# A graph kernel's edge loop: slab copies one group later, double-buffered routing lists, and slab products behind the next group's attribute product

## The chip, the cores and the metric

One NeuronCore of a Trainium2 chip runs the whole program. The metric is the device time of one execution in microseconds (us), lower is better; the kernel before takes 4524.32 us, the median of three runs (4523.6 to 4534.13).

## The reference

The inputs are 6250 nodes with 96 features each, 206250 edges sorted by destination (100000 random ones, their reverses, and a self loop for each node), and 32 attributes for every edge. Two blocks follow one another, each with a layer norm and a relu in front and a residual sum behind:

```python
def _egnn_conv(x, src, dst, edge_attr, W_msg, W_edge, W_root, b):
    msg = x[src] @ W_msg + edge_attr @ W_edge
    agg = jax.ops.segment_max(msg, dst, num_segments=x.shape[0])
    agg = jnp.where(jnp.isneginf(agg), 0.0, agg)
    return agg + x @ W_root + b
c1 = leaky_relu(_egnn_conv(X,  ..., W1_msg, W1_edge, W1_root, b1))
c2 = leaky_relu(_egnn_conv(c1, ..., W2_msg, W2_edge, W2_root, b2))
# second block, twice, with a relu between
agg = segment_sum(x[src], dst) / maximum(deg, 1)
h = x @ W_self + agg @ W_neigh + b
```

So each of the two max convolutions needs, for every edge, the product row of its source node (a gather of 206250 rows), plus the product of its attributes with a small weight, and then a maximum over the edges of a destination. The two mean convolutions need only sums over neighbours.

## The kernel before, in words

The edges, padded to 206848, are laid out so that each of the 128 partitions holds a run of 1616 consecutive edges. The edge loop walks along that run in 101 turns. A turn has four groups (g = 0 to 3), a group has four chunks of 128 edges, one edge per partition. There are two passes of this edge loop, one per max convolution (c = 0 and 1); the mean convolutions multiply the features by a dense adjacency matrix in slabs (`slabs` in DRAM, 50 of them), and those slabs are made on the side while the two edge loops run.

Work of one group, by engine:

- GpSimd (POOL) issues four indirect DMAs that gather the rows of 512 source nodes into `rows` (`gather_group`, L605 to L613). It waits for the indices staged by ScalarE (`stage_indices`, L894) and for VectorE to have used the buffer of the turn before (`added`).
- TensorE (PE) multiplies the attributes (`attr_product`, L1147, the matmul at L1153) one group ahead, and makes one window of an adjacency slab (`window`, L1209, four matmuls at L1215).
- VectorE (DVE) adds the gathered rows to the attribute product (L1475), then for each chunk makes one one-hot tile `win_key` for the window (L1468) and one step of the running maximum (L1484).
- ScalarE (ACT) makes the other one-hot tile in two instructions, `lo_offs` (L885, four activations) and `lo_hots` (L892), stages the gather indices for the next turn (L897), and copies the finished window from PSUM into `new_slab` (`copy_slab`, L899 to L907).

The windows belong to the turn before (`window(i - 1, c, g)`). Two PSUM banks take the windows by turns, and `win_lo` and `win_key` have two buffers each, so a window waits for the copy of the window two before it, and a one-hot tile for the window two before. Sixteen windows, from four turns (the quarters 0 to 3), fill one slab; ScalarE then stores it (`store_slab`, L962, a DMA of 1568 KB), and the first copy of the next slab, in quarter 0 at g = 0, waits until that store has landed (L903, L904).

In the routed turns (turns 21 to 100 of pass 0, 1 to 100 of pass 1, 180 in all, as a hardware loop of four turns per iteration) the rows of group 3 are not gathered by DMA. TensorE makes them: `collect` (L1158, matmuls at L1163, blocks 0 to 5, two blocks in each of the groups 1 to 3) multiplies a one-hot matrix with the node table; ScalarE copies each block out of PSUM (`copy_gone`, L918, two PSUM banks by turns); `spread` (L1167, 72 matmuls at L1174, in group 0 of the next turn) multiplies the blocks to the edges. VectorE writes the one-hot matrices from a list (`route`) between its steps (`next_hots`, L1528). So a routed turn issues 12 gathers, and its order on TensorE is, group by group, attribute product, then spread or two collects, then the window. On ScalarE it is `lo_offs`, `stage_indices`, `lo_hots`, two `copy_gone`, `copy_slab`. All these are written out by hand and tied by semaphores; there is no planner.

The turns 1 to 20 of pass 0 are unrolled and carry one-time work at their head: turning keys (turns 1 to 7), finding ends, slots and routes (8 to 12), and in turns 12 to 18 making the lists. Each of those turns makes up to four quads (`quads_at`, 26 in all, each for four turns of edges): VectorE writes 16 one-hot tiles `rank_hot` (`find_rank_hots`, L1639), TensorE multiplies them (`list_rels`, L1291, L1300), ScalarE copies the result to `rel_rows` (L1008), and the sync engine (SP) stores it (L464). There is one `rank_hot` buffer and one `rel_rows` buffer, so each quad waits for the products, and for the store, of the quad before. Turn 19 waits for all stores before it starts on the table (L1010, L468).

## Time and profile before

| what | value |
|---|---|
| median of three runs | 4524.32 us |
| profiled execution | 4520.58 us |
| its span, first to last instruction | 4518.8 us |
| mean granted TensorE clock | 0.902 |
| PE, DVE, ACT, POOL busy | 3770.2, 3127.6, 2390.3, 2643.6 us |
| edge loop, pass 0: unrolled turns | about 150 to 604 us |
| routed turns, pass 0 and pass 1 | about 604 to 1960 and 2085 to 3780 us |

### The profile page before, as it was taken

What the parts mean: (1) busy time and instruction counts of PE and PEld (TensorE: products, weight loads), DVE (VectorE), ACT (ScalarE), POOL (GpSimd) and SP (SyncE); (2) the same over time, 40 slices, a digit from 0 to 9 for tenths busy, and PEclk for the clock granted to TensorE, in tenths of its full rate; (3) what the DMA queues carried; (4) which work ended last, traced back from release to release, by engine and by line L of the source; (5) the groups of instructions that cost most, each with busy time, mean ns of one, the idle gap of its engine ahead of it and who ended that gap; (6) DMA issues with size and microseconds to landing.
All of it is one profiled execution on the core that took longest, in us unless ns stands there. A gap on an engine that the chain in (4) does not pass through costs nothing.

```text
span 4518.8 us, 116545 instructions
## 1 busy us (share of the span) xinstructions
PE 3770.2 (83%) x32992; PEld 2767.5 (61%) x32992; DVE 3127.6 (69%) x10974; ACT 2390.3 (53%) x6898; POOL 2643.6 (59%) x2692
## 2 busy tenths in 40 slices
PE   5544578898898898867889889889889885999999
PEld 5212256666666666655666666666666664777777
DVE  4877678888888888837888888888888885311111
ACT  3443466666666666635666666666666665100000
POOL 5675566776677676756667677767767665100000
PEclk9567689999999999968999999999999996899999
DMA  4333344444444444434444444444444443666676
GB/s 129 93 97 102 89 118 141 150 139 133 148 141 139 143 149 132 142 94 122 148 148 129 144 145 135 143 149 130 143 148 137 136 149 96 223 237 240 253 277 221
DMA packets 222414, 670.06 MB, mean 148 GB/s; under 512 B 77571, under 2 KB 83986, under 8 KB 202866
## 3 DMA queue, kind: packets, MB, share of 16 engines
q1 hardware_dynamic: 123462, 451.80, 29.5%
q0 software_dynamic: 84992, 132.32, 13.5%
q10 hardware_dynamic: 13612, 82.69, 4.4%
q14 instruction: 300, 2.46, 0.2%
q8 instruction: 48, 0.79, 0.1%
HBM read 419.69 MB, written 246.90 MB: 148 GB/s over the span
## 4 chain that ended last, share of the span: by engine, by line
PE 51%; DMA 15%; issue 11%; DVE 9%; POOL 7%; ACT 5%; DVEq 1%; ACTq 1%; SPq 0%; POOLq 0%
PE psum L1163 13%; PE psum L1094 13%; PE psum L1215 10%; DMA slabs<-new_slab 10%; PE psum L1153 7%; PE psum L1174 6%; POOL rows L611 5%; DMA rows<-table,idx 4%; ACT lo_off L885 2%; POOL agg L681 2%; DVE scanned L1484 2%; DVE win_key L1468 2%; PE psum L1070 2%; DVE rank_hot L1645 1%; ACT win_lo L892 1%
## 5 line engine op out<-in xcount | busy, mean ns | idle before, releaser
L611 POOL DMA_INDIRECT rows<-table,idx x2512 | 2476.1, 986 | 1133.7 <-issue 738.9
L1215 PE MATMUL psum<-win_key,win_lo 128*128 128x392 bf16 x3200 | 728.9, 354 | 474.1 <-ACT win_lo L892 263.3
L1468 DVE TENSOR_SCALAR win_key<-iota_k,keyT 128x392 bf16<-128x392 f16 x3200 | 1061.6, 332 | 25.9 <-PE psum L1215 21.7
L885 ACT ACTIVATE lo_off<-iota_k,loT 128x128 f16<-128x128 f16 x3200 | 1021.2, 392 | 45.6 <-issue 45.0
L1484 DVE SCALAR_TENSOR_TENSOR scanned<-scanned,maskf,psum 128x96 f32<-128x96 f32 x3232 | 986.3, 305 | 5.2
L906 ACT CAST new_slab<-psum 128x392 bf16<-128x392 f32 x800 | 388.2, 485 | 1009.0 <-PE psum L1215 690.6
L1215 PEld LDWEIGHTS psum<-win_key,win_lo 128*128 128x128 bf16 x3200 | 287.8, 102 | 774.0 <-ACT win_lo L892 316.4
L1475 DVE TENSOR_TENSOR psum<-rows,psum 128x384 f32<-128x384 f32 x628 | 350.3, 558 | 536.0 <-PE psum L1153 247.3
L1153 PE MATMUL psum<-w_edge,attr 128*128 128x384 f32 x1620 | 670.7, 517 | 11.7 <-DMA attr<-in_attr_s_dram 10.7
L1163 PE MATMUL psum<-tparts,xs 128*128 128x288 bf16 x4410 | 649.7, 306 | 0.0
L1163 PE MATMUL psum<-tparts,hot_odd 128*128 128x288 bf16 x4508 | 600.0, 287 | 12.5 <-issue 12.5
L1174 PEld LDWEIGHTS psum<-gone,xs 128*128 128x128 bf16 x12960 | 570.7, 98 | 64.3 <-issue 40.4
L1094 PE MATMUL psum<-hparts,slab 128*128 128x288 bf16 x4804 | 595.7, 288 | 0.7 <-ACT root L802 0.7
L1163 PEld LDWEIGHTS psum<-tparts,xs 128*128 128x128 bf16 x4410 | 461.9, 105 | 213.7 <-issue 55.4
L1174 PE MATMUL psum<-gone,xs 128*128 128x96 bf16 x12960 | 580.2, 206 | 0.0
L1163 PEld LDWEIGHTS psum<-tparts,hot_odd 128*128 128x128 bf16 x4508 | 442.4, 98 | 190.0 <-issue 54.1
L1094 PEld LDWEIGHTS psum<-hparts,slab 128*128 128x128 bf16 x4804 | 472.4, 98 | 122.0 <-ACT root L802 1.0
L892 ACT ACTIVATE win_lo<-lo_off 128x512 bf16<-128x512 f16 x800 | 503.9, 630 | 5.7
L921 ACT CAST gone<-psum 128x288 bf16<-128x288 f32 x1092 | 406.9, 390 | 68.0 <-PE psum L1163 45.8
L1382 DVE TENSOR_REDUCE agg<-psum 128x96 f32<-128x288 f32 x100 | 45.6, 457 | 547.4 <-PE psum L1094 547.4
L1524 DVE TENSOR_SCALAR xs<-route,node_f 128x512 bf16<-128x512 f16 x1092 | 384.3, 353 | 0.0
L1153 PEld LDWEIGHTS psum<-w_edge,attr 128*128 128x128 f32 x1620 | 310.3, 202 | 112.2 <-issue 20.8
(182 smaller groups left out, 1983.6 us busy)
## 6 DMA issues: line engine op xcount, KB each, us to landing
slab<-slabs SPq DMA_DIRECT2D x100, 1568.0 KB, 6.6
scanned_rows<-scanned SPq DMA_DIRECT2D x202, 768.0 KB
slabs<-new_slab ACTq DMA_DIRECT2D x50, 1568.0 KB
route<-routes SPq DMA_DIRECT2D x186, 320.0 KB
attr<-in_attr_s_dram SPq DMA_DIRECT2D x204, 256.0 KB
rows<-table,idx POOLq DMA_INDIRECT x2512, 2.5
table<-msg SPq DMA_DIRECT2D x20, 240.0 KB
out_dram<-xs ACTq DMA_DIRECT2D x9, 240.0 KB
```

Of the source, the lines that this page charges most:

```text
L611: pool.indirect_dma_start(rows[:, g, k, :], None, table, bass.IndirectOffsetOnAxis(ap=idx[:, g, k:k + 1], axis=0)).then_inc(landed(c, g)[0 ...
L885: last = nc.scalar.activation(lo_off[:, r, :], iota_k[:, 0:P], ACT.Abs, bias=loT[:, ds(at + r, 1)], scale=-1.0)
L892: nc.scalar.activation(win_lo[:, w % 2, :, :], lo_off[:, :, :], ACT.Relu, bias=1.0, scale=-1.0).then_inc(los_hot, 1)
L906: nc.scalar.copy(new_slab[:, :, node:node + WIN], ps_win[g % 2][:, 0:KEYS].rearrange("p (k d) -> p k d", d=WIN)).then_inc(wins_copied, 1)
L921: nc.scalar.copy(gone[:, s, :], ps_gone[s % 2]).then_inc(gone_copied, 1)
L1094: last = nc.tensor.matmul(ps_win[s % 2][:, 0:PARTS * D], slab[:, s % SLABS, k, :], hparts[q][:, k, :], start=k == 0, stop=done and k == en ...
L1153: ins = nc.tensor.matmul(ps_e[g], attr[:, par, g * P:(g + 1) * P], w_edge[c][:, :, :].rearrange("p k d -> p (k d)"), start=True, stop=not ...
L1163: last = nc.tensor.matmul(ps_gone[s % 2], hot1[par][:, at:at + P], tparts[:, s * TPB + t, :], start=t == 0, stop=t == (LAST_TPB if s == BL ...
L1174: last = nc.tensor.matmul(ps_e[PEG][:, k * D:(k + 1) * D], hot2[:, s, k * P:(k + 1) * P], gone[:, s, j * D:(j + 1) * D], start=False, stop ...
L1215: last = nc.tensor.matmul(ps_win[w % 2][:, 0:KEYS], win_lo[:, w % 2, r, :], win_key[:, w % 2, r, :], start=r == 0, stop=r == WCH - 1)
L1468: return nc.vector.tensor_scalar(win_key[:, w % 2, r, :], iota_k[:, 1:], keyT[:, ds(at, 1)], None, ALU.is_equal)
L1484: nc.vector.scalar_tensor_tensor(scanned[:, par, s, :], before, m, ps_e[g][:, k * D:(k + 1) * D], ALU.add, ALU.max).then_inc(stepped, 1)
```

## The change

It has three parts.

1. `copy_last_window` on ScalarE copies the window of the group before, after this group's `lo_hots`; in a routed group it stands ahead of the two `copy_gone`. Quarter 0 has no copy at g = 0, and its g = 1 copies window 0. The last group of quarter 3 flushes: it also copies its own window, before the slab is stored. This holds for the unrolled turns too.
2. `last_window` on TensorE, in the routed turns only, makes the window of the group before, behind the attribute product of this group and ahead of its collects or spread. Quarter 3 makes its last window at its end.
3. The lists: `rank_hot` has two buffers, `rel_rows` has room for four quads (all of a turn), and SP stores them with one DMA at the head of the next turn instead of one for each quad.

```diff
-                rank_hot = sb("rank_hot", [P, 4 * CPG, P], fp16, routing)
+                rank_hot = sb("rank_hot", [P, 2, 4 * CPG, P], fp16, routing)
-                rel_rows = sb("rel_rows", [BLOCKS, 4, P], fp16, routing)
+                rel_rows = sb("rel_rows", [BLOCKS, 4 * QUADS_PER, P], fp16, routing)
+            def store_rels(us):
+                sp.wait_ge(rels_copied, us[-1] + 1)
+                of = range(us[0] * 4, min(us[-1] * 4 + 4, TURNS))
+                skip = 1 if of[0] == 0 else 0
+                sp.dma_start(routes[of[0] + skip - 1:of[-1], 0:SLOTS].rearrange("i (s r) -> s i r", s=BLOCKS),
+                             rel_rows[:, skip:len(of), :]).then_inc(rels_stored, 16)
...
-                    for u in quads_at(i):
-                        sp.wait_ge(rels_copied, u + 1)
...
+                    if quads_at(i - 1):
+                        store_rels(quads_at(i - 1))
                     if i == SPLIT_AT:
                         sp.wait_ge(routes_stored, 48)
-                        sp.wait_ge(rels_stored, 16 * QUADS)
+                        sp.wait_ge(rels_stored, 16 * len(QUAD_BREAKS))
...
+            def copy_last_window(i, c, g, quarter, flush=True):
+                if g > 0:
+                    copy_slab(i, c, g - 1, quarter)
+                elif quarter > 0:
+                    copy_slab(i - 1, c, GPI - 1, quarter - 1)
+                if flush and (quarter, g) == (3, GPI - 1):
+                    copy_slab(i, c, g, quarter)
...
                     lo_hots(i - 1, c, g)
                     if g > 0:
+                        copy_last_window(i, c, g, quarter, False)
                         copy_gone(i + 1, c, 2 * g - 2)
                         copy_gone(i + 1, c, 2 * g - 1)
-                    copy_slab(i, c, g, quarter)
+                        if (quarter, g) == (3, GPI - 1):
+                            copy_slab(i, c, g, quarter)
+                    else:
+                        copy_last_window(i, c, g, quarter)
...
-                        if u > 0:
-                            act.wait_ge(rels_stored, 16 * u)
+                        if u >= QUADS_PER:
+                            act.wait_ge(rels_stored, 16 * (u // QUADS_PER))
...
+            def last_window(i, c, g, quarter):
+                if g > 0:
+                    window(i - 1, c, g - 1)
+                elif quarter > 0:
+                    window(i - 2, c, GPI - 1)
...
                     if g == 0:
+                        last_window(i, c, g, quarter)
                         attr_product(i, c, PEG, par, pairs, more=True)
                         spread(i, c)
                         pe.wait_ge(hot1_made, hot1_no(i + 1, c))
                     else:
+                        last_window(i, c, g, quarter)
                         collect(i + 1, c, 2 * g - 2, 1 - par)
                         collect(i + 1, c, 2 * g - 1, 1 - par)
-                    window(i - 1, c, g)
+                if quarter == 3:
+                    window(i - 1, c, GPI - 1)
...
-                if u >= 1:
-                    dve.wait_ge(rels_made, u)
+                if u >= 2:
+                    dve.wait_ge(rels_made, u - 1)
```

## Rows read from the trace of the kernel before

**Rows 1.** The page's busy time by engine.
```profile
PE 3770.2 (83%) x32992; PEld 2767.5 (61%) x32992; DVE 3127.6 (69%) x10974; ACT 2390.3 (53%) x6898; POOL 2643.6 (59%) x2692
```

**Rows 2.** Waits in 2300 to 3700 us: engine, line, releaser: total us, times, longest.
```profile
ACT new_slab L906 <- DMA slabs<-new_slab: 149.5, 20, 8.9
...
PE psum L1215 <- ACT win_lo L892: 117.9, 39, 7.0
```

**Rows 3.** Groups of instructions on POOL, same stretch: busy us, mean ns, idle before.
```profile
L611 POOL DMA_INDIRECT rows<-table,idx x996 | 981.0, 985 | 419.7 <-issue 291.8 <-ACT idx L897 90.7 <-DVE psum L1475 36.0
```

**Rows 4.** Timeline of PE: start, us, engine, line, operands, count, idle before.
```profile
2418.76 3.22 PE L1174 MATMUL psum<-gone,xs 128*128 128x96 bf16 x72
...
2431.60 0.84 PE L1215 MATMUL psum<-win_key,win_lo 128*128 128x392 bf16 x2 [5.43 <-ACT win_lo L892]
...
2441.60 3.22 PE L1174 MATMUL psum<-gone,xs 128*128 128x96 bf16 x72
...
2451.16 0.84 PE L1215 MATMUL psum<-win_key,win_lo 128*128 128x392 bf16 x4 [0.45 <-ACT win_lo L892]
...
2486.42 0.76 PE L1174 MATMUL psum<-gone,xs 128*128 128x96 bf16 x14
```

**Rows 5.** Timeline of ACT across the slab store of quarter 3.
```profile
2418.32 0.34 ACTq L965 DMA_DIRECT2D slabs<-new_slab  x1
...
2420.51 0.63 ACT L892 ACTIVATE win_lo<-lo_off 128x512 bf16<-128x512 f16 x1
...
2429.23 0.48 ACT L906 CAST new_slab<-psum 128x392 bf16<-128x392 f32 x1 [8.09 <-DMA slabs<-new_slab]
...
2430.79 0.18 ACT L897 COPY idx<-src_i 128x4 int32 x1
```

**Rows 6.** Timeline of POOL across the same store.
```profile
2426.13 0.94 POOL L611 DMA_INDIRECT rows<-table,idx  x1 [0.30 <-issue]
2431.85 1.00 POOL L611 DMA_INDIRECT rows<-table,idx  x1 [4.78 <-ACT idx L897]
```

**Rows 7.** Windows: PE, PEld, DVE, ACT, POOL busy, PEclk, DMA share, GB/s.
```profile
2430.00:2432.00 2.00, 0.40 (x2) 0.22 (x3) 2.00 (x10) 2.00 (x8) 0.15 (x1) 0.50 0.00 0
```

**Rows 8.** Who waited for the slab stores (L965), whole span: us, times.
```profile
  ACT new_slab L906: 315.7, 43
```

**Rows 9.** The idle time before rank_hot (L1645): us, times.
```profile
  PE psum L1300: 33.4, 18
```

**Rows 10.** Timeline of DVE in an unrolled turn with four quads.
```profile
448.74 2.74 DVE L1645 TENSOR_SCALAR rank_hot<-iota_k,rank_f 128x128 f16<-128x128 f16 x16 [1.71 <-PE psum L1300]
...
463.94 0.56 DVE L1475 TENSOR_TENSOR psum<-rows,psum 128x384 f32<-128x384 f32 x1 [1.35 <-PE psum L1153]
...
471.58 0.56 DVE L1475 TENSOR_TENSOR psum<-rows,psum 128x384 f32<-128x384 f32 x1 [1.47 <-PE psum L1153]
```

**Rows 11.** Timeline of ACT in the unrolled turn before that one.
```profile
441.18 0.48 ACT L906 CAST new_slab<-psum 128x392 bf16<-128x392 f32 x1 [0.96 <-PE psum L1215]
...
442.87 0.63 ACT L892 ACTIVATE win_lo<-lo_off 128x512 bf16<-128x512 f16 x1
444.46 0.48 ACT L906 CAST new_slab<-psum 128x392 bf16<-128x392 f32 x1 [0.96 <-PE psum L1215]
```

**Rows 12.** Timeline of POOL in an unrolled turn with four quads.
```profile
495.97 0.94 POOL L611 DMA_INDIRECT rows<-table,idx  x1 [11.30 <-DVE psum L1475]
```

**Rows 13.** Timeline of DVE across the store of rows 5: groups 1 and 2.
```profile
2422.98 0.55 DVE L1475 TENSOR_TENSOR psum<-rows,psum 128x384 f32<-128x384 f32 x1
...
2429.03 0.56 DVE L1475 TENSOR_TENSOR psum<-rows,psum 128x384 f32<-128x384 f32 x1 [1.33 <-DMA rows<-table,idx]
```

**Rows 14.** Timeline of PE in the unrolled turn with four quads.
```profile
455.69 1.87 PE L1300 MATMUL psum<-rank_hot,block_rel 128*6 128x128 f16 x16 [3.10 <-DVE rank_hot L1645]
```

**Rows 15.** Timeline of ACT: copies of the lists that waited for a store.
```profile
371.81 0.57 ACT L1008 CAST rel_rows<-psum 6x512 f16<-6x512 f32 x1 [7.90 <-DMA routes<-rel_rows]
...
543.31 0.25 ACT L1008 CAST rel_rows<-psum 6x128 f16<-6x128 f32 x1 [2.02 <-DMA routes<-rel_rows]
```

More of the change, by code:

```diff
@@ L459, in edge_loop_ends @@
                         load_table(0)
-                    for u in quads_at(i):
-                        sp.wait_ge(rels_copied, u + 1)
-                        of = quad_groups(u)
-                        skip = 1 if u == 0 else 0
-                        sp.dma_start(routes[of[0] + skip - 1:of[-1], 0:SLOTS].rearrange("i (s r) -> s i r", s=BLOCKS),
-                                     rel_rows[:, skip:len(of), :]).then_inc(rels_stored, 16)
+                    if quads_at(i - 1):
+                        store_rels(quads_at(i - 1))
                     if i == SPLIT_AT:
                         sp.wait_ge(routes_stored, 48)
-                        sp.wait_ge(rels_stored, 16 * QUADS)
+                        sp.wait_ge(rels_stored, 16 * len(QUAD_BREAKS))
                         first_routes(0)
@@ L929, in edge_turn_routed @@
                     if g > 0:
+                        copy_last_window(i, c, g, quarter, False)
                         copy_gone(i + 1, c, 2 * g - 2)
                         copy_gone(i + 1, c, 2 * g - 1)
-                    copy_slab(i, c, g, quarter)
+                        if (quarter, g) == (3, GPI - 1):
+                            copy_slab(i, c, g, quarter)
+                    else:
+                        copy_last_window(i, c, g, quarter)
             def split_table(c, j):
@@ L1003, in edge_loop_ends @@
                     for u in quads_at(i):
-                        n = len(quad_groups(u))
+                        n, at = len(quad_groups(u)), u % QUADS_PER * 4
                         act.wait_ge(rels_made, u + 1)
-                        if u > 0:
-                            act.wait_ge(rels_stored, 16 * u)
-                        nc.scalar.copy(rel_rows[:, 0:n, :], psum[0:BLOCKS, 6 + u % 2, 0:n * P].rearrange("s (i r) -> s i r", r=P)).then_inc(rels_copied, 1)
+                        if u >= QUADS_PER:
+                            act.wait_ge(rels_stored, 16 * (u // QUADS_PER))
+                        nc.scalar.copy(rel_rows[:, at:at + n, :], psum[0:BLOCKS, 6 + u % 2, 0:n * P].rearrange("s (i r) -> s i r", r=P)).then_inc(rels_copied, 1)
                     if i == SPLIT_AT:
-                        act.wait_ge(rels_stored, 16 * QUADS)
+                        act.wait_ge(rels_stored, 16 * len(QUAD_BREAKS))
                         act.wait_ge(route_known, 1)
@@ L1300, in list_rels @@
                         last = nc.tensor.matmul(psum[0:BLOCKS, 6 + u % 2, n * P:(n + 1) * P], block_rel[:, :, i * CPG + k],
-                                                rank_hot[:, n * CPG + k, :], start=k == 0, stop=k == CPG - 1)
+                                                rank_hot[:, u % 2, n * CPG + k, :], start=k == 0, stop=k == CPG - 1)
                 last.then_inc(rels_made, 1)
@@ L1639, in find_rank_hots @@
             def find_rank_hots(u):
-                if u >= 1:
-                    dve.wait_ge(rels_made, u)
+                if u >= 2:
+                    dve.wait_ge(rels_made, u - 1)
                 for n, i in enumerate(quad_groups(u)):
                     for k in range(CPG):
-                        last = nc.vector.tensor_scalar(rank_hot[:, n * CPG + k, :], iota_k[:, 0:P], rank_f[:, i * CPG + k:i * CPG + k + 1],
+                        last = nc.vector.tensor_scalar(rank_hot[:, u % 2, n * CPG + k, :], iota_k[:, 0:P], rank_f[:, i * CPG + k:i * CPG + k + 1],
                                                        None, ALU.is_equal)
```

## The prediction

> **What bounds the kernel now.** I read the page's busy line first [rows 1]: TensorE is busy 83% of the span, VectorE 69%, GpSimd 59%. No engine is full, so the averages say only where to look. The routed turns fill about 3000 of the 4519 us, so I read the waits of 1400 us of them [rows 2], the gathers' group in the same stretch [rows 3], and then one iteration of four turns engine by engine.
>
> The start of `spread` marks a turn on TensorE [rows 4]. From 2418.76 to 2441.60 is 22.84 us: that is quarter 0. The next three, from 2441.60 to 2486.42, take 44.82 us, 14.94 us each. In these TensorE hardly idles (0.45 us before one window), so it is the bound there. The quarter 0 turn is 7.9 us longer than the others, and this is what there is to win.
>
> Where do the 7.9 us come from? ScalarE issues the slab store at 2418.32; the copy of window 0 waits for its landing and starts at 2429.23, after 8.09 us of idleness [rows 5]. All of ScalarE's program stands behind that wait: the indices of group 1 are staged only at 2430.79, so GpSimd, which had issued without a break, sits idle 4.78 us [rows 6]; and `lo_hots` of group 1 comes late, so TensorE's window 1 waits 5.43 us [rows 4]. TensorE then runs at a granted clock of 0.50, that is 1.2 GHz, right after this idle stretch [rows 7]. Over the whole run 43 copies waited for a store, 315.7 us in all [rows 8], 7.3 us each; in the 1400 us stretch 149.5 us of waiting on ScalarE go with 117.9 us on TensorE [rows 2].
>
> How long is an iteration on average, and what is the next floor? In 1400 us GpSimd issued 996 gathers [rows 3], 48 for an iteration, so 20.75 iterations of 67.5 us. A gather with the gap behind it takes (981.0 + 291.8) / 996 = 1.278 us; 48 of them take 61.3 us. The rest, (90.7 + 36.0) / 20.75 = 6.1 us, is waiting. So even a perfect cure of the stall ends at GpSimd's 61.3 us, 6.2 us below now.
>
> In the unrolled turns with lists, VectorE waits between two sets of one-hot tiles for the products of the one buffer: 33.4 us in 18 waits [rows 9], one shown with 1.71 us [rows 10]. Behind the lists each group has a wait of 1.35 to 1.47 us for the attribute product [rows 10]. It comes from a ring through ScalarE: `lo_hots`, window, copy, `lo_offs`, `lo_hots`; copies start 3.28 us apart [rows 11], while VectorE's own work in a group takes 2.4 us (463.94 to 471.58 is two groups, 3.8 us each, less a wait of 1.4 us). GpSimd is no bound there: it idles 11.30 us in such a turn [rows 12].
>
> **Part 1 and 2, the routed turns.** No instruction is added; ScalarE's 16 copies and TensorE's 16 windows per iteration only change place. Read as one string, TensorE's order differs by three swaps a turn: the attribute product of the next group now precedes the window. What changes is who waits in quarter 0. I go through it with the times of rows 4 to 6 and of VectorE [rows 13].
>
> - The store is issued at the same point, since the last window of quarter 3 is flushed: 2418.32, landed by 2429.2.
> - ScalarE finishes `lo_hots` of group 0 at 2421.1. It now has no copy there. It does `lo_offs` of group 1 and stages the indices (1.3 us for both: a copy's start to the next `lo_hots` is 1.69 us, and 0.4 us of it is the copy [rows 11]), the latter once VectorE has added group 1 (2422.98 [rows 13]), and is through `lo_hots` of group 1 (0.63 us) at about 2424.3. Only then does it wait for the store.
> - GpSimd's next gathers find their indices and start at 2427.4 instead of 2431.85: 4.5 us of its wait go. The indices of group 2 come at about 2429.2 + 0.4 (copy) + 0.8 (two `copy_gone`) + 1.3 = 2431.8, plus the 1.06 us from staging to gather seen in rows 5 and 6: 2432.9 against 2432.5 wanted. The indices for the following turn come some 1.3 us late by the same count. GpSimd keeps about 1.9 us of waits an iteration.
> - TensorE makes window 1 inside the old gap. What stands behind the stalled copy is now `copy_gone` of blocks 0 and 1, and collect 2 waits for it: to 2429.2 + 0.4 + 0.4, about 2430.1. So a wait of TensorE stays, but it ends 1.5 us sooner than 2431.60, and window 1 is already done (0.84 us by the row of a window at full clock, of which the tail overlaps what follows, so I count 0.7): 2.2 us.
> - The swaps put an attribute product into the 0.45 us that TensorE idled before a window [rows 4]. I take two of three such turns: 0.9 us.
> - VectorE's group 2 still waits for gathers that land late, in the store's shadow, to 2429.03 [rows 13]. That is not changed, and it keeps the quarter 0 turn from falling to 14.9 us.
>
> Sum: 2.2 + 0.9 = 3.1 us an iteration, 67.5 to 64.4 us. GpSimd's sum, 61.3 + 1.9 = 63.2 us, lies below, so it allows this. Bounds: nothing below 0 follows from these rows except a later landing (a rival below); above, GpSimd's floor gives 6.2 us. I take 3.1 us, and 43 iterations as many as copies waited [rows 8]: 133 us.
>
> The wait added on TensorE (collect 2 for the stalled copies) has windows 2 and 3, collects 3 to 5 and the next spread queued behind it; VectorE needs from them window 1, already made, and then the attribute product of the next turn, so it is late only if TensorE comes back after about 2433.
>
> **Part 3, the lists.** The second `rank_hot` buffer takes away nearly all of 33.4 us, since a product set takes 1.87 us [rows 14] and the one-hot tiles for it 2.74 us [rows 10], so the set two before is always done: 32 us. What is late next is TensorE's last set, as before. The later copies (part 1) break the ring through ScalarE. In a list turn I count one of its three waits, 1.4 us, the other two being held by the list copies and products just ahead: 7 turns, 10 us. The seven turns with keys have the same ring; one wait each, about 8 us, between 0 and 20. Turns 8 to 11, 19 and 20 I leave at 0. The store moves from inside the turn to SP's head of the next, behind the store of the scanned rows and ahead of the load of attributes, which used to stand behind four stores and now comes sooner. The next lists' first copy needs it landed about 2.7 + 1.9 = 4.6 us into the turn; landing was 2.02 us once and 7.90 us with a large load beside it [rows 15], so it is hidden but once or twice, 0 to 8 us. At turn 19 ScalarE waits for the last store, where before it waited about 1 us for its last window: 0. Together 50 us, bounds 25 to 75.
>
> **Sum.** 4520.6 (the profiled execution, 1.8 us above its span) - 133 - 50 = 4337.6 us. The median of the runs is 3.7 us above the profiled one: 4341 us.
>
> **Rivals.**
>
> *The wait only moves* (0.18). TensorE idles from collect 1's end to 2430 but for window 1, stays at 1.2 GHz after it, and the collects behind it, at half speed, give back most of the gain. For it: rows 7; against it: window 1 and the indices are free. Gain 0.7 us x 43 = 30, lists 50: 4444 us.
>
> *GpSimd's floor* (0.20). The shorter gap leaves the clock at 2.4 GHz and TensorE catches up; the iteration ends near 61.7 us. 5.8 x 43 = 249, lists 60: 4215 us. The Trainium skill, TensorE: Matmul & The Clock Gate, Part 1, says that the throttled state is the default and activity lifts it; rows 7 agree, with 0.50 after 5.43 us of idleness.
>
> *Denser gathers get longer* (0.07). A gather's mean is 0.985 us where undisturbed ones take 0.94 us [rows 3, 6]; 41 ns is what it suffers from others today. If the closer packing doubles this, GpSimd's 48 gathers take 2.0 us more, its sum is 65.2 us, and the gain 2.3 us: 99 + 50, 4375 us. The Trainium skill, SBUF — State Buffer, Who interferes with whom, has a rule that speaks for this and so against the change: some VectorE instructions hold a port pair that GpSimd shares, and the second to come is blocked in full. The extra 41 ns agree with it as far as they go.
>
> *Only one half works* (0.03): the lists turn out hidden and part 1 alone remains, 4391 us.
>
> *Slower* (0.04). GpSimd no longer pauses during the store, so the gathers of group 1 run beside its tail. The slab then lands later, and copy, `copy_gone`, collect 2 and the indices of group 2 all shift with it, one for one. It decides from 3.1 + 50 / 43 = 4.3 us of delay in each iteration; at 5 us it gives 4341 + 215 = 4556 us. Against it: only gathers issued from 2427.4 on are new, 2 us before the landing.
>
> **How the numbers follow.** My forecast has 0.48. For 8 in 10 I go from near GpSimd's floor to near the moved wait: 4220 to 4435 us. Faster by more than 0.3% (about what a measurement here can tell from no change) 0.94, within it 0.02, slower 0.04.
>
> **What would show it.** Right: in quarter 0 TensorE's longest idle time stands before collect 2 and ends about 0.9 us after the slab copy starts; the spread to spread time is near 20.5 us there and 14.5 us elsewhere; GpSimd's wait for the indices shrinks from 4.4 us to under 2 us an iteration; the waits before `rank_hot` are gone and a list turn is some 6 us shorter. Wrong: collects at half clock with the turn near 22 us; gathers with a mean above 1.02 us; slab copies that wait longer than before for a store landing later than 11 us after its issue.

## The result, and the profile after

The changed kernel takes 4249.85 us, the median of four runs (4241.68 to 4262.91), against 4523.96 us before in the same series. The ratio is 0.9396 (95% interval 0.9364 to 0.9428): 274 us less, where 183 were forecast. The sign and the range (4220 to 4435) hold; the size was a third too small. The profiled execution took 4246.8 us with a span of 4245.0.

The page of the kernel after, busy time by engine (answers [rows 1]):

```profile
PE 3696.4 (87%) x32992; PEld 2723.0 (64%) x32992; DVE 3101.0 (73%) x10974; ACT 2365.7 (56%) x6898; POOL 2648.3 (62%) x2692
```

The instruction counts of these engines are those of before. TensorE's busy time fell by 74 us with the same 32992 matmuls, so a part of them ran faster: a first sign that the clock belongs to the story.

The waits of the kernel after, 2200 to 3400 us (engine, line, releaser: total us, times, longest; answers [rows 2]):

```profile
ACT new_slab L909 <- PE psum L1241: 80.2, 63, 3.0
DVE psum L1501 <- DMA rows<-table,idx: 65.3, 40, 3.1
PE psum L1241 <- DVE win_key L1494: 54.1, 62, 2.6
ACT new_slab L909 <- DMA slabs<-new_slab: 53.1, 16, 4.0
DVE psum L1501 <- issue: 47.8, 19, 2.7
POOL rows L614 <- ACT idx L900: 29.1, 86, 1.8
...
PE psum L1179 <- ACT gone L933: 15.0, 13, 1.9
```

The same 1200 us of the kernel before:

```profile
ACT new_slab L906 <- PE psum L1215: 224.7, 266, 2.7
ACT new_slab L906 <- DMA slabs<-new_slab: 133.0, 18, 8.9
...
PE psum L1215 <- ACT win_lo L892: 104.1, 35, 7.0
...
POOL rows L611 <- ACT idx L897: 79.7, 39, 5.4
```

TensorE's wait for `win_lo` is gone from the list, and ScalarE's wait for the store is down from 133.0 to 53.1 us. The first row of before deserves as much attention, and the prediction did not read it: 266 times ScalarE waited for the window of its own group, 224.7 us. After it is 63 times and 80.2 us.

Who waited for the slab stores in the kernel after, whole span (answers [rows 8], 315.7 us in 43 waits):

```profile
  ACT new_slab L909: 131.4, 38
```

GpSimd's gathers in the kernel after, 2150 to 3450 us (count, busy us, mean ns, idle before; answers [rows 3]):

```profile
L614 POOL DMA_INDIRECT rows<-table,idx x998 | 990.3, 992 | 310.8 <-issue 275.9 <-ACT idx L900 31.5 <-DVEq L1573 3.4
```

Busy and idle time add up to 1301 us, the whole stretch; the 31.5 us behind `idx` are nearly all the ordinary 0.3 us gap that a staged index happens to end. So GpSimd issues without a break, 1.304 us a gather; the 48 gathers of an iteration take 62.6 us.

One quarter 0 of the kernel after. TensorE (start, us, engine, line, operands, count, idle before; answers [rows 4]):

```profile
2185.08 3.22 PE L1190 MATMUL psum<-gone,xs 128*128 128x96 bf16 x72
...
2193.05 0.82 PE L1241 MATMUL psum<-win_key,win_lo 128*128 128x392 bf16 x4 [0.98 <-DVE win_key L1494]
2194.61 2.13 PE L1179 MATMUL psum<-tparts,xs 128*128 128x288 bf16 x16 [0.73 <-ACT gone L933]
...
2202.31 3.22 PE L1190 MATMUL psum<-gone,xs 128*128 128x96 bf16 x72
```

ScalarE in the same turn (answers [rows 5]):

```profile
2184.57 0.34 ACTq L981 DMA_DIRECT2D slabs<-new_slab  x1
...
2190.19 0.20 ACT L900 COPY idx<-src_i 128x4 int32 x1 [1.39 <-DVE psum L1501]
2190.29 0.62 ACT L895 ACTIVATE win_lo<-lo_off 128x512 bf16<-128x512 f16 x1
2193.76 0.48 ACT L909 CAST new_slab<-psum 128x392 bf16<-128x392 f32 x1 [2.85 <-DMA slabs<-new_slab]
```

GpSimd there (answers [rows 6]):

```profile
2190.91 0.97 POOL L614 DMA_INDIRECT rows<-table,idx  x1 [0.30 <-issue]
2192.19 0.94 POOL L614 DMA_INDIRECT rows<-table,idx  x1 [0.30 <-issue]
```

and the granted clock behind that wait of TensorE, where [rows 7] had 0.50 (us, then PE, PEld, DVE, ACT, POOL busy, PEclk, DMA share, GB/s):

```profile
2194.00:2196.00 2.00, 1.39 (x12) 1.13 (x13) 1.87 (x6) 2.00 (x8) 1.39 (x3) 1.00 0.18 35
```

This turn lasts 17.23 us (the mean of its kind is 18.28) instead of some 22. The copy still waits 2.85 us for the store, but the indices and `lo_hots` of group 1 stand ahead of it. Window 1 is made inside the gap, the collects run at 2.4 GHz, and GpSimd notices nothing.

To compare kernels I take the starts of `spread` between 2150 and 3450 us, as in the prediction, and average each of the four turns of an iteration. The columns q0 to q3 are the quarters 0 to 3. Beside them stands how many pairs of collects ran longer than 2.45 us (2.12 or 2.25 us is the time at 2.4 GHz), and what they took beyond 2.14 us in all.

| kernel | q0 | q1 | q2 | q3 | iteration | slow collects, extra us |
|---|---|---|---|---|---|---|
| before | 22.36 | 14.94 | 14.99 | 15.19 | 67.48 | 19, 28.2 |
| after | 18.28 | 14.36 | 14.44 | 15.50 | 62.58 | 6, 9.0 |
| copies alone | 19.71 | 14.30 | 14.38 | 15.32 | 63.71 | 11, 16.6 |
| windows alone | 22.14 | 14.99 | 15.04 | 15.78 | 67.96 | 19, 29.2 |
| copies and windows | 19.02 | 14.37 | 14.44 | 15.16 | 62.99 | 9, 13.4 |
| before, no store wait | 19.52 | 14.92 | 14.99 | 15.16 | 64.59 | 13, 14.1 |
| before, warmed | 21.07 | 14.97 | 15.14 | 15.18 | 66.36 | 7, 10.2 |
| after, no store wait | 18.53 | 14.37 | 14.48 | 15.14 | 62.52 | 4, 4.6 |
| after, eleven gathers | 19.59 | 14.36 | 14.42 | 14.36 | 62.74 | 14, 22.6 |

By stage the gain is 62.2 us up to the first `spread` (615.57 before, 553.35 after), 87.7 us from the first to the last `spread` of pass 0 (1322.92 and 1235.20) and 120.8 us in pass 1 (1668.16 and 1547.35). Between the passes nothing changes (147.4 and 147.3 us), behind the last `spread` little (764.7 and 761.8). Together these make the 273.8 us between the two spans.

The table has one more thing to read. Quarters 1 and 2 are 0.58 and 0.55 us shorter in the kernel after, but quarter 3 is 0.31 us longer (15.19 and 15.50). There TensorE waits for VectorE's `win_key`, 0.68 us a turn, and VectorE for gathers that have not landed, 2.3 us a turn. With eleven gathers quarter 3 takes 14.36 us, so it is there that GpSimd's pace shows. In quarter 0 of the kernel after TensorE still idles 2.8 us a turn over this stretch (5.6 us before), 2.0 us of it for `win_key` and 0.8 us ahead of collect 2.

### The profile page after: what moved, and what is told of

Same layout as the page of the kernel before. It is cut to its first block, busy times and chain, and to the rows that moved or that the text cites. A ratio compares the mean times of both kernels' runs of the same rounds, so it can differ in the third digit from the quotient of the medians.

```text
span 4245.0 us, 116463 instructions
## 1 busy us (share of the span) xinstructions
PE 3696.4 (87%) x32992; PEld 2723.0 (64%) x32992; DVE 3101.0 (73%) x10974; ACT 2365.7 (56%) x6898; POOL 2648.3 (62%) x2692
## 4 chain that ended last, share of the span: by engine, by line
PE 46%; DVE 14%; issue 13%; DMA 13%; POOL 10%; ACT 2%; DVEq 1%; SPq 0%; ACTq 0%; POOLq 0%
PE psum L1110 14%; PE psum L1179 13%; DMA rows<-table,idx 8%; POOL rows L614 7%; PE psum L1241 6%; PE psum L1169 5%; PE psum L1190 5%; DMA slabs<-new_slab 4%; DVE scanned L1510 3%; DVE win_key L1494 3%; POOL agg L684 2%; PE psum L1086 2%; DVE rank_hot L1671 2%; DVE psum L1501 1%; ACT lo_off L888 1%
## 5 line engine op out<-in xcount | busy, mean ns | idle before, releaser
L1241 PE MATMUL psum<-win_key,win_lo 128*128 128x392 bf16 x3200 | 685.6, 338 | 230.9 <-DVE win_key L1494 219.8
L1241 PEld LDWEIGHTS psum<-win_key,win_lo 128*128 128x128 bf16 x3200 | 296.6, 99 | 653.7 <-issue 303.6
L1169 PE MATMUL psum<-w_edge,attr 128*128 128x384 f32 x1620 | 699.0, 520 | 11.9 <-DMA attr<-in_attr_s_dram 10.9
L1179 PE MATMUL psum<-tparts,xs 128*128 128x288 bf16 x4410 | 608.7, 293 | 47.0 <-ACT gone L933 46.3
L1179 PEld LDWEIGHTS psum<-tparts,xs 128*128 128x128 bf16 x4410 | 438.1, 100 | 201.3 <-ACT gone L933 62.0
L909 ACT CAST new_slab<-psum 128x392 bf16<-128x392 f32 x800 | 377.3, 472 | 332.0 <-PE psum L1241 197.4
L933 ACT CAST gone<-psum 128x288 bf16<-128x288 f32 x1092 | 419.2, 402 | 251.8 <-PE psum L1179 250.2
L1169 PEld LDWEIGHTS psum<-w_edge,attr 128*128 128x128 f32 x1620 | 280.0, 201 | 62.6 <-issue 24.6
```

The lines of the kernel that those rows point to most:

```text
L933: nc.scalar.copy(gone[:, s, :], ps_gone[s % 2]).then_inc(gone_copied, 1)
L1169: ins = nc.tensor.matmul(ps_e[g], attr[:, par, g * P:(g + 1) * P], w_edge[c][:, :, :].rearrange("p k d -> p (k d)"), start=True, stop=not ...
L1179: last = nc.tensor.matmul(ps_gone[s % 2], hot1[par][:, at:at + P], tparts[:, s * TPB + t, :], start=t == 0, stop=t == (LAST_TPB if s == BL ...
L1241: last = nc.tensor.matmul(ps_win[w % 2][:, 0:KEYS], win_lo[:, w % 2, r, :], win_key[:, w % 2, r, :], start=r == 0, stop=r == WCH - 1)
```

## The experiments

### The three parts, one by one

The lists alone (part 3 of the diff):

```diff
-                if u >= 1:
-                    dve.wait_ge(rels_made, u)
+                if u >= 2:
+                    dve.wait_ge(rels_made, u - 1)
```

> The kernel before with part 3 alone (two rank_hot buffers, four quads in rel_rows, one store at the head of the next turn). My reckoning: nearly all of the 33.4 us of waits before rank_hot go, the routed turns stay as they are: 4524 - 32 = 4492 us, ratio 0.993. Rival (the lists are hidden behind the ring through ScalarE or behind gathers): under 8 us, ratio above 0.998. If the lists were the larger part of the unrolled turns' 62 us gain: 4470 us or less.

4487.43 us against 4528.38, ratio 0.9913 (0.9896 to 0.9929): 41 us less by the medians, 39 by the ratio, a little more than the 32 expected. The iteration is untouched (67.46 us), the first `spread` starts at 573.76, 41.8 us earlier.

The later copies alone (part 1), TensorE's order as before:

```diff
                     if g > 0:
+                        copy_last_window(i, c, g, quarter, False)
                         copy_gone(i + 1, c, 2 * g - 2)
                         copy_gone(i + 1, c, 2 * g - 1)
-                    copy_slab(i, c, g, quarter)
...
```

> The kernel before with part 1 alone (ScalarE copies a window one group later; TensorE's order unchanged). If the order on ScalarE is the cause, quarter 0 shrinks almost as in the kernel after, TensorE's other three turns stay at 14.94 us: iteration about 63.5 to 64.5 us, 4524 - 43 x 3.5 - 25 = about 4350 us, ratio 0.96. Rival (only copies and windows together help): ratio above 0.985.

4305.6 us, ratio 0.9501 (0.9484 to 0.9518): 226 us by the ratio. One part of three carries more than four fifths of the gain. It works in the unrolled turns too: the first `spread` starts 30.0 us earlier (585.56). By the table it takes 2.65 us from quarter 0, and 0.6 us from each of the next two turns as well, which the expectation had left at 14.94 us.

The later windows alone (part 2), ScalarE's order as before:

```diff
                     else:
+                        last_window(i, c, g, quarter)
                         collect(i + 1, c, 2 * g - 2, 1 - par)
                         collect(i + 1, c, 2 * g - 1, 1 - par)
-                    window(i - 1, c, g)
...
```

> The kernel before with part 2 alone (TensorE makes a window one group later, behind the attribute product; ScalarE's copy still stands at the end of the window's own group). The three turns should shorten from 14.94 to 14.4 us by the swap, while the quarter 0 turn keeps its 22 us, as lo_hots of group 1 still stands behind the store: iteration about 66 us, 4524 - 43 x 1.6 = about 4455 us, ratio 0.985. Rival: ScalarE now waits in each group for a window that comes a group later, and delays indices and one-hots: no gain or slower, ratio 1.00 or more.

4542.5 us, ratio 1.0038 (1.0019 to 1.0058): slightly slower, as the rival had it and not as expected. The timeline of TensorE says why the swap by itself has nothing to give; the columns are those above:

```profile
2217.78 0.84 PE L1225 MATMUL psum<-win_key,win_lo 128*128 128x392 bf16 x4 [0.45 <-ACT win_lo L892]
...
2224.35 0.82 PE L1225 MATMUL psum<-win_key,win_lo 128*128 128x392 bf16 x4 [0.37 <-issue]
...
2238.70 1.49 PE L1225 MATMUL psum<-win_key,win_lo 128*128 128x392 bf16 x4 [5.78 <-ACT win_lo L892]
2239.98 3.97 PE L1163 MATMUL psum<-tparts,xs 128*128 128x288 bf16 x16
```

The 0.45 us of idleness that the attribute products were to fill [rows 4] is still there, and what ends it is still ScalarE's `win_lo`. It now stands before the window between two pairs of collects, where no attribute product passes. The long stall is there too (5.78 us), with its half clock behind it: 1.49 us for a window, 3.97 us for a pair of collects.

Copies and windows without the lists:

```diff
-                rank_hot = sb("rank_hot", [P, 2, 4 * CPG, P], fp16, routing)
+                rank_hot = sb("rank_hot", [P, 4 * CPG, P], fp16, routing)
```

(and the rest of part 3 taken back with it).

> The kernel after without part 3 (old lists). If the parts add up: the time after plus what part 3 brings, 4250 + 32 = about 4282 us, ratio 0.9465. If the lists bring nothing once the copies are later: 4250 us.

4291.3 us, ratio 0.9471 (0.9454 to 0.9487). The windows bring 0.0030, some 14 us, on top of the copies (the two intervals overlap at their edge), and the lists, by the step from 0.9471 to 0.9396, 34 us more.

What do the copies do in an ordinary turn? TensorE in the kernel with the copies alone:

```profile
2255.16 3.22 PE L1187 MATMUL psum<-gone,xs 128*128 128x96 bf16 x72
2258.22 0.83 PE L1228 MATMUL psum<-win_key,win_lo 128*128 128x392 bf16 x4
2258.89 0.81 PE L1166 MATMUL psum<-w_edge,attr 128*128 128x384 f32 x2
2259.53 2.12 PE L1176 MATMUL psum<-tparts,xs 128*128 128x288 bf16 x16
2261.49 0.83 PE L1228 MATMUL psum<-win_key,win_lo 128*128 128x392 bf16 x4
2262.16 2.12 PE L1176 MATMUL psum<-tparts,xs 128*128 128x288 bf16 x16
2264.11 0.83 PE L1228 MATMUL psum<-win_key,win_lo 128*128 128x392 bf16 x4
...
2269.46 3.22 PE L1187 MATMUL psum<-gone,xs 128*128 128x96 bf16 x72
```

No bracket is left: the turn of 14.30 us is TensorE's work end to end. In the old order ScalarE waited for its own group's window before it made the one-hot tile for the next; in the new one it copies a window that is already finished. That removes 0.6 us from quarters 1 and 2, and the wait behind the store is the largest case of the same order. Quarter 3 gains nothing in this kernel (15.32 us), and there VectorE waits 2.3 us a turn for gathers that have not landed.

### The wait for the store

Two slab buffers, so that no copy waits for a store that has just been issued:

```diff
-                if (quarter, g) == (0, 0):
-                    act.wait_ge(slab_stored, v * 4 + (c * CSLABS + 1) * 16)
+                if (quarter, g) == (3, 0):
+                    act.wait_ge(slab_stored, v * 4 + ((c * CSLABS + 1) * 16 - 12))
...
-                with act.Fori((FIRST[c] - 1) // 4, CSLABS) as j:
...
+                with act.Fori(0, (end - begin) // 2) as jj:
+                    of_pair(jj, 0)
+                    of_pair(jj, 1)
```

> The kernel before with two slab buffers in turns, so that the first copy of a slab waits for no store (the store of the slab before must have landed only by quarter 3); nothing of the change. If the store wait is the whole cause of the long quarter 0, TensorE's turn there falls from 22 to 15 to 17 us and GpSimd's gathers (61.3 us an iteration) become the bound: iteration about 62.3 us, 4528 - 44 x 5.2 = about 4300 us, ratio 0.95. Rival (the gathers landing late in the store's shadow, and the loop's end, keep quarter 0 long): iteration above 65 us, ratio above 0.975.

> The kernel after with the same two slab buffers. If GpSimd is the bound now, the wait that is left (3.3 us of ScalarE a slab) is hidden: 4235 to 4255 us, ratio 0.936 to 0.94. Rival (the store wait still sets quarter 0): 2 us an iteration less, about 4165 us, ratio 0.92.

4479.26 us on the kernel before (ratio 0.9895, 0.9867 to 0.9924) and 4312.06 us on the kernel after (0.953, 0.9505 to 0.9554), the latter 60 us slower than the change itself. The totals are spoiled by the edit's own cost. Two buffers need a loop body of eight turns on ScalarE, and the waits of the first kernel show what that brings:

```profile
ACT lo_off L886 <- issue: 71.7, 9, 8.7
```

Nine times in 1200 us, once for each doubled body, ScalarE stands 8 us at the start of the loop, no shorter than the store held it before (7.3 us a time [rows 8]). In the kernel after, with a body of four turns, the same place costs 1.0 us (19.9 us in 19 waits). So the two totals say little on the store. The single turns of the first run say more. A quarter 0 at the start of a doubled body takes 23.2 us on average (ten turns between 2150 and 3450 us); one in the middle of a body, where ScalarE waits neither for the store nor at the loop's start, takes 19.6 us (nine turns). That is 2.8 us below the 22.36 us of before and well above the 15 to 17 us expected, so the 4300 us would have been missed without the doubled body too: the store wait is not the whole cause of the long quarter 0.

The wait taken away without a second buffer: the store sends another tile that rests during the routed turns, so the transfers stay and no copy has to wait for them (the slabs of these turns are not stored):

```diff
-                if (quarter, g) == (0, 0):
+                if (quarter, g) == (0, 0) and not other[0]:
                     act.wait_ge(slab_stored, v * 4 + (c * CSLABS + 1) * 16)
...
+                              keyT[:, 0:HI * P // 2].bitcast(bf16) if other[0] else
                               new_slab[:, :, :].rearrange("p k d -> p (k d)")).then_inc(slab_stored, 16)
```

> The kernel before, but in the routed turns the slab stores send a resting tile (keyT) of the same size instead of new_slab, so no copy has to wait for them; the transfers stay (the slabs of these turns are not stored). ScalarE's loop is not doubled, which in e5 brought waits for its own instructions of up to 8.7 us at every second loop end. If the store wait is the main cause of the long quarter 0: that turn falls from 22.3 to about 18.5 us, iteration 63.3 us, 4525 - 44 x 4.2 = about 4340 us, ratio 0.96. Rival (e5 was right, the wait is worth only 45 us in all): ratio 0.985 or more.

> The kernel after with the same resting tile in the stores (the slabs of the routed turns are not stored). If GpSimd's gathers bound it, the 3.3 us a slab that ScalarE still waits are hidden: ratio to before 0.937 to 0.941, no change against the kernel after. Rival (the store wait still sets quarter 0): 2 us an iteration, ratio 0.92.

Before: 4397.82 us against 4522.26, ratio 0.9728 (0.9706 to 0.975), between the 0.96 expected and the rival's 0.985. After: 4238.86 us, ratio 0.9372 (0.9351 to 0.9394), whose interval overlaps that of the change itself. So the 3.3 us that a copy on average still waits for the store in the kernel after (53.1 us in 16 waits) are hidden, and GpSimd's gathers say behind what (2150 to 3450 us):

```profile
L614 POOL DMA_INDIRECT rows<-table,idx x999 | 991.1, 992 | 309.9 <-issue 282.9 <-ACT idx L900 23.1 <-DVEq L1579 2.7
```

It issues without a break here too, 1.302 us a gather, 62.5 us for 48, and the iteration takes 62.52 us.

The removal of the wait altogether is worth 123 us in the kernel before, while the reordering on ScalarE, which leaves the wait in, is worth 226, of which some 30 lie ahead of the first `spread`, where this run changes nothing. The table splits the rest: quarter 0 falls to 19.52 us by the one and to 19.71 us by the other, but the ordinary turns stay at 14.92 us by the one and fall to 14.30 us by the other.

What keeps quarter 0 at 19.5 us when nothing waits for the store? TensorE in that kernel:

```profile
2232.01 0.82 PE L1221 MATMUL psum<-win_key,win_lo 128*128 128x392 bf16 x4 [2.96 <-DVE win_key L1474]
2232.67 3.79 PE L1169 MATMUL psum<-tparts,xs 128*128 128x288 bf16 x16
```

and VectorE:

```profile
2228.24 0.56 DVE L1481 TENSOR_TENSOR psum<-rows,psum 128x384 f32<-128x384 f32 x1 [2.74 <-DMA rows<-table,idx]
```

In this turn gathers land late, VectorE makes its tile late, and TensorE's pair of collects behind the wait takes 3.79 us, as at half clock. Over the stretch TensorE idles 3.8 us in a quarter 0, all of it for `win_key`; VectorE waits there 1.9 us a turn for gathers and 1.3 us for TensorE's attribute product. The prediction had counted on late gathers to stay, and they do. That the store is what delays them is not shown: VectorE waits for gathers in quarters 2 and 3 of this kernel as well, 1.1 us a turn each.

### Late gathers, the clock, and GpSimd's floor

Less data to gather beside the store: the last two gathers of group 2 fetch 32 rows instead of 128:

```diff
-                        rows[:, g, k, :], None, table,
+                        rows[0:n, g, k, :], None, table,
```

> The kernel before, but in the routed turns the last two gathers of group 2 fetch 32 rows instead of 128 (the rest of these rows is stale, so the messages of those edges are not computed). If the quarter 0 stall and TensorE bound the kernel before, fewer rows bring little: 0 to 20 us, ratio above 0.995. If GpSimd already sets the pace there: 60 us or more.

> The kernel after with the same lighter gathers (the messages of those edges are not computed). If GpSimd is its bound, an iteration loses up to 2 to 4 us until TensorE's 57.5 us and its waits in quarter 0 stop it: 4250 - 44 x 2.5 = about 4140 us, ratio 0.915. Rival (TensorE or the store wait is the bound): within 15 us of 4250, ratio 0.936 to 0.94.

4497.91 us, ratio 0.9947 (0.9927 to 0.9967), and 4258.62 us, ratio 0.941 (0.9384 to 0.9435), the same as the change itself. The instructions of the second say why GpSimd gained nothing (ns: least, median, most):

```profile
L615 POOL DMA_INDIRECT rows<-table,idx x2512: 862/947/1926, 75.7 to 3498.0; - x194
```

The shortest of all 2512 gathers took 862 ns, the median 947: a gather of a quarter of the rows costs GpSimd at best 9% less. Between 2150 and 3450 us the mean of all is 1000 ns, no less than the 992 ns of the kernel after. The pair doesn't relieve what it was made to relieve. The 24 us of the first may come from earlier landings, of gathers or of the store; it cannot tell which.

Filler matmuls ahead of window 1 of quarter 0, in the kernel before, to keep TensorE's clock up during the stall (they write the window's PSUM bank, so the wait for its copy moves ahead of them):

```diff
+                for _ in range(fill):
+                    nc.tensor.matmul(ps_win[w % 2][:, 0:KEYS], ones16[:, :], iota_k[:, 0:KEYS], start=True, stop=True)
                 pe.wait_ge(wins_hot, win_no(v, c, w) + 1)
```

> The kernel before with 20 matmuls of 392 columns on resting tiles put ahead of window 1 in quarter 0 (3.3 us at full clock, inside TensorE's idle 5.4 us, their result is overwritten). If the half clock after the stall costs what it seems to, 4 us of work at half speed an iteration are saved half: 4525 - 44 x 1.7 = about 4450 us, ratio 0.984. Rival (ScalarE and VectorE set the end of quarter 0, the clock costs nothing): ratio above 0.995.

4486.02 us against 4522.26, ratio 0.9924 (0.9903 to 0.9946): 34 us, half of the 75 us expected. TensorE in one turn of it:

```profile
2211.83 3.48 PE L1213 MATMUL psum<-iota_k,ones 128*128 128x392 f16 x20
2218.74 0.87 PE L1217 MATMUL psum<-win_key,win_lo 128*128 128x392 bf16 x4 [3.43 <-ACT win_lo L892]
2219.41 3.79 PE L1163 MATMUL psum<-tparts,xs 128*128 128x288 bf16 x16
```

The fillers were too few to cover this stall, and the pair of collects behind it still took 3.79 us. Over the stretch they saved the clock in 12 of 19 iterations (7 slow pairs are left); (28.2 - 10.2) / 19 = 0.95 us of collect time an iteration, and the iteration fell by 1.12 us. So what the half clock costs is paid in full as far as this run can tell: TensorE does not catch up before the iteration ends.

GpSimd relieved: eleven of the twelve gathers of a routed turn, in the kernel after (the messages of the twelfth are not computed):

```diff
-                        gather_group(i, c, g, staged_no(i, c, g))
+                        gather_group(i, c, g, staged_no(i, c, g), CPG - (g == 2))
```

> The kernel after with 11 gathers in a routed turn instead of 12 (the fourth of group 2 is left out, its messages are not computed). Gathers of 32 rows in e8 took GpSimd as long as those of 128, so that run relieved nothing; this one takes 4 x 1.30 = 5.2 us an iteration off GpSimd. If it is the bound, the iteration falls from 62.6 us to what TensorE and quarter 0 need, 60 to 61.4 us: 4250 - 44 x 1.9 = about 4165 us, ratio 0.921. Rival (TensorE with the wait in quarter 0 is the bound already): within 15 us of the kernel after, ratio 0.937 to 0.941.

4232.86 us, ratio 0.936 (0.9339 to 0.9381), some 16 us less than the change by the ratio, with overlapping intervals, and near the rival's 0.937 to 0.941 instead of the expected 0.921. GpSimd now has slack, as an iteration has 44 gathers instead of 48. Yet the iteration in pass 1 stays at 62.74 us; in pass 0 it falls from 62.5 to 61.6 us (1216.87 us between first and last `spread` against 1235.20), and that is where its gain is. The turn that begins at 2350.75, on TensorE:

```profile
2358.39 0.82 PE L1241 MATMUL psum<-win_key,win_lo 128*128 128x392 bf16 x4 [1.07 <-DVE win_key L1494]
2362.10 2.83 PE L1179 MATMUL psum<-tparts,xs 128*128 128x288 bf16 x16 [2.89 <-ACT gone L933]
```

and on ScalarE:

```profile
2350.32 0.34 ACTq L981 DMA_DIRECT2D slabs<-new_slab  x1
...
2361.26 0.49 ACT L909 CAST new_slab<-psum 128x392 bf16<-128x392 f32 x1 [6.05 <-DMA slabs<-new_slab]
```

Here the store does bound. It is so over the whole stretch: of the 3.4 us that TensorE idles in a quarter 0, 3.1 us stand ahead of collect 2. The three ordinary turns are TensorE's work without a gap (14.36 to 14.42 us), and quarter 0 grows to 19.59 us, because collect 2 waits 2.89 us for `gone` behind the copy behind the store. 3 x 14.38 + 19.59 = 62.7 us is TensorE's own iteration with the store in it, and 48 x 1.304 = 62.6 us is GpSimd's. The changed kernel sits where two bounds meet: take one away (the store in one run, a twelfth of the gathers in another) and the other holds the time. Both at once were not tried, so what lies below them is open. VectorE's wait at the start of its loop, 2.5 us in each iteration of the kernel after, was not tried either.

## Why the prediction was right, and where its terms were off

**The mechanism of quarter 0 held.** Indices and `lo_hots` of group 1 pass the stalled copy, window 1 falls into the gap, and the wait moves to collect 2, which starts 0.85 us after the copy (0.9 forecast). GpSimd's wait for indices fell to 29.1 us in 19 iterations, 1.5 us each, as forecast (under 2), and nearly all of that is the ordinary gap. The gathers' mean is 992 ns, below the 1020 ns that would have spoken for denser gathers getting longer. The Trainium skill, SBUF — State Buffer, Who interferes with whom, says that some VectorE instructions hold a port pair that GpSimd shares; the trace shows 7 ns more than [rows 3] with the gathers packed closer, not the 41 ns of that rival. Two signs missed. TensorE's longest wait is for VectorE's `win_key` and not before collect 2: 0.98 and 0.73 us in the turn shown, 2.0 and 0.8 us a turn over the stretch. And quarter 0 takes 18.28 us, not the 20.5 forecast.

**The term for the clock was missing.** The prediction priced the earlier resumption at 1.5 + 0.7 = 2.2 us and put nothing for collects that no longer run at half clock [rows 7]. In the kernel before a slow pair of collects stood in each of 19 iterations, 28.2 / 19 = 1.48 us each; in the kernel after in 6 of 21, 9.0 / 21 = 0.43 us. That is 1.05 us an iteration, and in the warmed kernel such time counted in full. The Trainium skill, TensorE: Matmul & The Clock Gate, Part 1, says that the throttled state is the default and activity lifts it; the trace agrees, with a granted clock of 1.00 behind waits of 0.98 and 0.73 us and 0.50 behind one of 5.43 us. The prediction named this as a mechanism, but only within a rival.

**The 0.9 us of the swaps had the wrong cause, and its size was luck.** The step was "an attribute product into the 0.45 us that TensorE idled", in two turns of three. With the windows alone the idle time stays; with the copies alone it goes. In the kernel after quarters 1 and 2 gain 0.58 + 0.55 = 1.1 us and quarter 3 loses 0.3 us to GpSimd's pace, which leaves 0.8 us. With eleven gathers the three turns are 2.0 us shorter than before. The row that would have shown the cause is ScalarE's wait for its own window, 224.7 us in 266 waits, which the prediction did not read.

**Where the 4.90 us lie.** Quarter 0 gives 22.36 - 18.28 = 4.08 us and the three other turns 0.82 us. In quarter 0 TensorE idles 2.75 us less, which stands against the forecast's 2.2, and its work takes 1.33 us less, 1.05 us of it in the collects. So the term of the clock is most of what the forecast of 3.1 us lacked. GpSimd's 62.6 us would have stopped anything more. Over both passes the routed turns gave 208 us, where 133 were forecast.

**GpSimd's floor.** The end state of the rival of this name is where the kernel is: GpSimd issues without a break. The floor itself was put too low, at 61.3 us; a gather takes 1.304 us with its gap instead of 1.278, which is 1.2 us over 48. The mean of a gather grew by 7 ns only. The rest is the gap: the prediction counted the idle time behind `issue` alone, 0.293 us a gather, and left out the gaps that a staged index happened to end. The rival's 4215 us is nearer to the result (35 us) than the forecast's 4341 (91 us), and it had the clock back at 2.4 GHz, as measured. But it is not the floor alone, as the run with eleven gathers shows.

**The lists and the unrolled turns: 62 us, where 50 were forecast.** Double buffering of `rank_hot` did what it should. The instructions on `rank_hot` in the kernel after, where [rows 9] had 33.4 us:

```profile
L1671 DVE TENSOR_SCALAR rank_hot<-iota_k,rank_f x404: 232/242/506, 345.4 to 485.8; 128x128 f16<-128x128 f16 x135
its engine sat idle before it (us, times) until:
who waited for it (us, times):
```

Nothing stands under the second line. SP stores the scanned rows once a turn, and so marks the turns. In the kernel before:

```profile
389.31 0.36 SPq L430 DMA_DIRECT2D scanned_rows<-scanned  x1
...
536.54 0.35 SPq L430 DMA_DIRECT2D scanned_rows<-scanned  x1
```

and in the kernel after, the same five list turns:

```profile
368.21 0.34 SPq L430 DMA_DIRECT2D scanned_rows<-scanned  x1
...
482.72 0.33 SPq L430 DMA_DIRECT2D scanned_rows<-scanned  x1
```

147.2 / 5 = 29.4 us before, 114.5 / 5 = 22.9 us after: 6.5 us a turn, "some 6" in the prediction. By the same marks the turns ahead of the lists give 11.2 us (8 forecast), the seven list turns 43.6 us (32 + 10 forecast), and the rest up to the first `spread` 7.4 us (nothing forecast). Two details of it were wrong. The 10 us that the copies were to add in the list turns do not add up with the lists: the same turns give 42.2 us with the lists alone, 9.3 us with the copies alone and 43.6 us in the kernel after, so once the lists are mended the copies bring 1.4 us there. And the ring also ran in turns 19 and 20, which the prediction left at 0. ScalarE there, in the kernel before:

```profile
599.38 0.48 ACT L906 CAST new_slab<-psum 128x392 bf16<-128x392 f32 x1 [1.60 <-PE psum L1215]
603.29 0.48 ACT L906 CAST new_slab<-psum 128x392 bf16<-128x392 f32 x1 [1.60 <-PE psum L1215]
```

Copies start 3.91 us apart, where [rows 11] has 3.28. TensorE runs at half clock there (0.50 granted from 590 to 600 us), and a window takes 1.47 us instead of 0.82, 0.65 us more: the ring carries it whole. With the copies alone this stretch (533.06 to 585.56) is 9.3 us shorter than before, with the lists alone it is no shorter.

## What to carry to other kernels

When an engine's program waits for a product of its own group before it makes the operand of the next, look for small equal waits in every group beside the large stall that caught the eye: the reordering that passes the stall cures both, and here the small ones in quarters 1 and 2 gave 1.1 us an iteration. Count what runs at half clock behind a stall as part of the stall's price (1.5 us behind 5.4 us here). Before the next change, relieve each suspected bound alone, and then both together: two bounds of 62.6 and 62.7 us hide each other, and either run alone reads "little or no gain".

## What the hardware showed that was not expected

- A gather of 32 rows takes GpSimd nearly as long as one of 128: 862 ns at the least against a median of 947 ns.
- A hardware loop on ScalarE with a body of eight turns instead of four waited up to 8.7 us at its start (71.7 us in 9 waits), against 1.0 us with four. The profile calls it "issue" and doesn't show for what. In the kernel after, VectorE too waits 2.5 us at the start of every iteration (47.8 us in 19 waits).
- The store of 1568 KB had landed, by the start of the copy that waited for it, 10.2 us after its issue on average in the kernel before (8.7 to 11.8), 9.7 us in the kernel after and 10.5 us both in the one with eleven gathers and in the one with the copies alone, which has all twelve. What moves the landing within this range stays open.
